# A block-sparse attention layer: ScalarE's order of far blocks, q and output, and the order of row tiles 1 and 2

**Profile.** How to read it: one execution, slowest core, us unless ns; L and a number is a source line. 1 busy time by engine, 2 the same in 40 slices (tenths; PEclk the granted TensorE clock), 3 DMA queues, 4 the chain that set the end, 5 groups by cost and what they waited for, 6 DMA issues and landing times. The chain is left out here.

```text
span 2393.1 us, 42078 instructions
## 1 busy us (share of the span) xinstructions
PE 2314.5 (97%) x13200; PEld 2037.1 (85%) x13200; DVE 1850.5 (77%) x6087; ACT 1491.4 (62%) x4161; POOL 1620.9 (68%) x1262
## 2 busy tenths in 40 slices
PE   6999999999999999999999999999987999999998
PEld 5799899989988898999899889888976788887787
DVE  8589898988888888989898888888882565566521
ACT  6577777777777777777777777777773111113343
POOL 2677877787787778778877877777763344444554
PEclk9999999999999999999999999999998999999999
DMA  5222222222232223222222322222225354453332
GB/s 172 74 61 60 75 74 60 69 78 63 54 86 63 66 55 91 58 64 74 73 58 63 86 61 60 67 73 54 67 80 186 130 197 145 162 177 118 113 121 79
DMA packets 143600, 213.32 MB, mean 89 GB/s; under 512 B 15008, under 2 KB 53280, under 8 KB 143392
## 3 DMA queue, kind: packets, MB, share of 16 engines
q1 hardware_dynamic: 137248, 196.17, 27.8%
q10 hardware_dynamic: 4224, 8.39, 0.9%
q0 software_dynamic: 1920, 6.24, 0.8%
HBM read 90.47 MB, written 53.22 MB: 60 GB/s over the span
## 5 line engine op out<-in xcount | busy, mean ns | idle before, releaser
L580 POOL TENSOR_TENSOR s_full<-s_full,rope 128x512 f32<-128x512 f32 x256 | 334.0, 1305 | 341.3 <-DMA s_swap<-s_full 341.1
L584 POOL TENSOR_TENSOR s_full<-s_full,s_swap 128x512 f32<-128x512 f32 x256 | 330.9, 1293 | 36.7
L581 POOL TENSOR_TENSOR s_swap<-s_swap,rope 128x512 f32<-128x512 f32 x256 | 330.7, 1292 | 0.0
L588 POOL TENSOR_TENSOR qk_lo<-s_full,qk_hi 128x512 fp32r<-128x512 f32 x256 | 326.5, 1294 | 0.0
L743 ACT ACTIVATE pt_hi<-bank 128x384 fp32r<-128x384 f32 (+1 forms) x384 | 174.8, 528 | 222.0 <-PE bank L682 221.6
L638 PE MATMUL bank<-wv_hi,xt_hi 128*128 128x256 f32 x1024 | 300.4, 293 | 0.0
L1040 POOL TENSOR_TENSOR o_lo<-o_raw,o_hi 128x2048 fp32r<-128x2048 f32 x32 | 147.2, 4601 | 221.4 <-ACT o_hi L1197 181.6
L749 ACT ACTIVATE bank<-bank,shift 128x512 f32<-128x512 f32 (+3 forms) x512 | 257.1, 502 | 60.1 <-DVE bank L854 59.7
L638 PE MATMUL bank<-wv_hi,xt_lo 128*128 128x256 f32 x1024 | 290.1, 283 | 0.0
L638 PE MATMUL bank<-wv_lo,xt_hi 128*128 128x256 f32 x1024 | 289.9, 283 | 0.0
L854 DVE TENSOR_REDUCE bank<-bank 128x8 f32<-128x512 f32 (+3 forms) x512 | 253.1, 494 | 0.0
(11 more groups left out here) (187 smaller groups left out, 6896.2 us busy)
## 6 DMA issues: line engine op xcount, KB each, us to landing
s_swap<-s_full SPq DMA_DIRECT2D x512, 128.0 KB, 2.3
o_scratch<-s_swap SPq DMA_DIRECT2D x128, 256.0 KB, 2.0
o_raw<-o_scratch SPq DMA_DIRECT2D x32, 1024.0 KB, 5.3
w_raw<-in_L_ffn_W SPq DMA_DIRECT2D x64, 256.0 KB, 3.0
xin<-in_L_attn_x SPq DMA_DIRECT2D x14, 1024.0 KB, 5.5
z_scratch<-z ACTq DMA_DIRECT2D x8, 1024.0 KB, 4.3
out<-x SPq DMA_DIRECT2D x32, 256.0 KB, 2.1
wq_raw<-in_L_attn_Wq SPq DMA_DIRECT2D x16, 256.0 KB, 3.0
```

The lines of the kernel that those rows point to most:

```text
L580: nc.gpsimd.tensor_tensor(s_full[k][:], s_full[k][:], rope[:, 0, :], ALU.mult).then_inc(cos_done[k], 1)
L581: nc.gpsimd.tensor_tensor(s_swap[k][:], s_swap[k][:], rope[:, 1, :], ALU.mult).then_inc(sin_done[k], 1)
L584: nc.gpsimd.tensor_tensor(s_full[k][:], s_full[k][:], s_swap[k][:], ALU.add).then_inc(roped[k], 1)
L588: nc.gpsimd.tensor_tensor(qk_lo[k][:], s_full[k][:], f32(qk_hi[k][:]), ALU.subtract).then_inc(lo_done[k], 1)
```

**Old kernel.**

- median of three runs: 2395.95 us (2394.24 to 2398.45)
- span of the profiled execution: 2393.1 us
- busy: PE, DVE, ACT, POOL: 97%, 77%, 62%, 68%
- attention stage (slices of high ACT load): about 31 of 40 slices
- POOL idle ahead of its cosine product (L580), DMA of the swap: 341.1 us
- ACT idle ahead of the first copy of transposed probabilities (L743): 221.6 us

**Task.**

```python
q = _rope((x @ Wq).reshape(b, n, H, HD)); k = _rope((x @ Wk).reshape(b, n, H, HD))
v = (x @ Wv).reshape(b, n, H, HD)
g_cmp, g_slc, g_swa = jnp.split(jax.nn.sigmoid(x @ Wg), 3, axis=-1)
p_cmp = jax.nn.softmax(jnp.where(cmp_mask, q @ mean_over_blocks(k) * scale, -1e30))
p_slc = jax.nn.softmax(jnp.where(slc_mask, q @ k * scale, -1e30))
p_swa = jax.nn.softmax(jnp.where(swa_mask, q @ k * scale, -1e30))    # causal, 64 back
o = p_cmp @ mean_over_blocks(v) * g_cmp + p_slc @ v * g_slc + p_swa @ v * g_swa
x = x + o.reshape(b, n, H * HD) @ Wo
```

**Patch.** ScalarE's iteration was output, q, far blocks of tile 2, far block of tile 1, values, k. It becomes far block of tile 1, q, far blocks of tile 2, output, values, k. VectorE mixes tile 1 ahead of tile 2, and TensorE scores tile 1 ahead of tile 2.

```diff
-    SCORED = [0, 3, 2, 1]
+    SCORED = [0, 3, 1, 2]
     MASKED = [3, 2, 1, 0]
-    MIXED = [0, 3, 2, 1]
+    MIXED = [0, 3, 1, 2]
...
-    FAR_AT = {2: 1, 1: 2}
+    FAR_AT = {1: 1, 2: 2}
...
             def body(p, k, j, project=True, score=True, end=True, values=True, output=True, split=False):
                 u = unit(p, k, j)
-                if output:
-                    output_out(u)
+                if end:
+                    mix_far(u - 2, 1)
                 if project:
                     evacuate(u, 0)
                 if end:
                     mix_far(u - 2, 2)
-                    mix_far(u - 2, 1)
+                if output:
+                    output_out(u)
                 if values:
                     values_high(u, j)
...
+                    dve.wait_ge(far_mixed, v * 2 + FAR_AT[1])
+                    mix_near(1)
                     dve.wait_ge(far_mixed, v * 2 + FAR_AT[2])
                     mix_near(2)
-                    dve.wait_ge(far_mixed, v * 2 + FAR_AT[1])
-                    mix_near(1)
+                    mix_window(v, 1)
                     mix_window(v, 2)
-                    mix_window(v, 1)
```

**Predicted.** The prediction took GpSimd's ring to set the pace: about 1.75 us added, less some 0.2 us of slack, 1.55 us in each of 125 units, 194 us more, so 2590 us, range 2545 to 2640; slower: 0.91.

**After the run.** The kernel now needs 8.2% more time.

The changed kernel took 2594.11 us (median of five runs, 2586.88 to 2596.85), the kernel before 2395.95 us beside it (2393.74 to 2398.45): a ratio of 1.0823, with a 95% interval of 1.081 to 1.0836, or 198 us more. The profiled execution spans 2585.1 us, 192.0 us more than the 2393.1 us of before.

The account below looks back on a forecast made before the run.

Parts of the forecast that it names:

- The ring: GpSimd's loop in the attention stage through q's subtraction, evacuation, swap and next rotation; forecast 1.55 us longer in 125 units.
- GpSimd's idle time before each rotation: GpSimd's 2.59 us idle before the next rotation, claimed to be the ring's own latency, unable to absorb a late swap.
- Three far blocks, the output and the store's issue: Work newly ahead of q's swap: 0.96, 0.59 and 0.34 us, 1.9 together, about 1.75 with ScalarE's overlaps.
- 0.2 us of slack: Gap between GpSimd's q subtraction and ScalarE's next q evacuation, 1005.42 to 1005.64, taken off the ring's added time.
- tile 1's block, ready earlier: ScalarE's tile 1 block, claimed to shrink TensorE's waits for probabilities, 10.9 us per 1,000; called a small gain.
- the prediction's case for the other side: GpSimd's slack absorbs the late swap and earlier tile 1 wins about 18 us: 2378 us; faster by over 0.2%: 0.05.

**Why the prediction was right in its sum, and the step that missed.**

The prediction said 2590 us, slower by 194; the kernel took 2594.11 us, slower by 198 us.

**The cause.** The main cause is the sync engine's queue. In each iteration the store of the output stands ahead of the swap of q's halves, and the change made the output later than q. With only these two DMA issues exchanged, and everything else as changed, the kernel took 2392.48 us, against 2594.11 us. With only the output's evacuation put back ahead of everything, and the issues left alone, it took 2393.2 us. So the whole loss came of the two together: a late output, and its store ahead of the swap. In one iteration of the changed kernel the swap of q was free to go at 1109.91 us, when q's evacuation ended, and was issued at 1111.69, 0.38 us after the store that had waited for the output. The Trainium skill, "DMA: Bandwidth & Descriptors", section "Anatomy of one DMA — SWDGE (gpsimd) path", says that DMA engines don't wait on semaphores and that any wait happens on the issuing sequencer before dispatch. The trace agrees: the swap lost its 1.78 us before its issue, and from issue to landing it took 2.4 us, before 2.3.

**The ring.** The prediction took GpSimd's idle time before each rotation (2.59 us) for the latency of a ring (subtraction, evacuation of q, swap, rotation, subtraction), not for slack. That held. Averaged over the 125 iterations that have both a store and a swap, one rotation of q came 13.36 us after the last in the kernel before and 14.92 us in the changed one, 1.56 us more. In the iterations whose times are given here it was 13.02 us (996.26 to 1009.28) and 14.68 us (1100.05 to 1114.73). The first of these rotations, and the issue of q's swap behind it, in the kernel before:

```profile
996.26 1.28 POOL L580 TENSOR_TENSOR s_full<-s_full,rope 128x512 f32<-128x512 f32 x1 [2.53 <-DMA s_swap<-s_full]
...
1006.27 0.46 SPq L494 DMA_DIRECT2D s_swap<-s_full  x1
```

Whoever had read GpSimd's 68% busy as room would have forecast no loss. The Trainium skill, "Perfetto Trace Analysis", section "Identifying the Most-Contended Engine", calls the engine with the highest occupancy the most contended and the one to optimise first, and judges TensorE's headroom by its weight loads rather than by its matmuls. In the changed kernel that would be TensorE, with 79% weight-load time. The trace agrees in so far as TensorE's idle time, 153.7 us ahead of the scores until GpSimd's subtraction, led to the ring; but 202 us came back without an instruction of TensorE touched.

**The sizes.** Three far blocks, the output and the store's issue were to add 1.75 us, less 0.2 us of slack, in 125 iterations. The additions held: the swap of q went out 1.78 us after q's evacuation, where it had been 0.03 us (1006.24 to 1006.27). The slack held by luck. It was read off one iteration as the whole gap between q's subtraction and the next evacuation (1005.42 to 1005.64), but 0.13 us of such a gap stays in the changed kernel (1109.18 to 1109.31), so between these two iterations the slack was 0.09 us, and the way from the subtraction to the next rotation grew by 1.69 us (3.86 to 5.55). Averaged over the 125 iterations the gap went from 0.33 to 0.16 us, and that is near the 0.2 us. The loss per iteration, 198 us / 125, is 1.58 us; 1.55 was forecast. With the output between q and the far blocks, the three blocks' 0.86 us came back as 0.87 us of span in each iteration, in one run.

**The step that missed.** The prediction said that tile 1's block, ready earlier, makes TensorE's waits for probabilities shrink. In the changed kernel they grew: in the 1,000 us from 600 to 1600 the weight loads of the scores waited 16.9 us for them, 53 times, before 10.9 us, 15 times; the matmuls' own waits for them, 3.1 us against 4.4, were small in both. Tile 2's blocks now stand behind q, and q stands behind GpSimd's subtraction, so a long ring drags the probabilities along. With the swap ahead of the store the ring is short, and the same order of blocks and tiles had the weight loads wait 7.3 us, 19 times; the kernel took 0.9984 of the time before (interval 0.9974 to 0.9993); with the output evacuated ahead of everything, as it had been, and only tile order and far blocks changed, it took 0.9981 (0.9971 to 0.999). That is about 4 us, where the prediction's case for the other side had 18 us. How these 4 us are made up was not separated, and those waits are not shown to be their source: with the output ahead they were 9.5 us, 15 times, hardly less than the 10.9 us of before.

**What was ruled out.** Late probabilities of tile 2 or a late output bank, as causes of the loss, fall with the exchanged DMA issues, since both stay late there in ScalarE's program and the time is back. TensorE's clock isn't it either: the mean granted clock was 0.989 before and 0.982 after (1.00 and 0.98 from 600 to 1600 us), near the upper of its two levels (2.4 GHz) in both, and two of the three products of the value projections (128x256) take 283 ns in either kernel. The steps of the ring, from q's subtraction over its evacuation and swap to GpSimd's next subtraction, hold no instruction of TensorE, and in that stretch of the changed kernel ScalarE waited for TensorE ahead of an evacuation only twice.

**What to carry to other kernels.**

A queue that issues DMAs is a program in order: here a store that waited held up the swap behind it by 1.78 us in each iteration. When a producer moves later, look for everything that stands behind its store in the issuing engine's program, and put transfers that a ring needs ahead of those that nobody waits for. Follow the idle time of an engine once around the loop before calling it slack: if the transfer it waits for depends on that engine's own last work, each added tenth of a microsecond is paid in every iteration. And read a wait table as the last arrival, not as the cause: in the kernel with the output between q and the far blocks it named VectorE's probabilities as what TensorE waited for (50.9 us in 1,000), while GpSimd's ring set the pace.

**What the runs showed of the hardware that was not expected.**

The store puts 256 KB on the same queue directly ahead of the swap, and that cost the swap nothing to be seen. From the swap's issue to GpSimd's start it was 3.01 us before (1006.27 to 1009.28, issued 0.72 us behind the store), 3.04 us after (0.38 us behind the store), 2.98 us with the output between q and the far blocks (0.39 us behind it), and 3.15 us with the swap ahead of the store. These are single iterations; the medians of the 125 are 3.01, 3.03, 3.02 and 3.14 us. What the store cost was its wait and its issue, not its bytes.
